# Attention pass of a convolution, attention and MoE block: six PSUM banks for the scores, one for the sums, and K/Q, V and the permuted results in one bank

**Profiler page.** One profiled execution on the slowest core, in us unless ns is written; L12 is line 12 of the kernel. 1 busy time (PEld: TensorE's weight loads), 2 busy tenths in 40 slices (PEclk: granted clock), 3 DMA queues, 4 the chain that ended last, 5 costly groups with the idle time before them and its releaser, 6 DMA issues. The chain is left out here.

```text
span 1561.5 us, 28869 instructions; the slowest of 8 cores (1551.8 to 1561.5 us)
## 1 busy us (share of the span) xinstructions
PE 1422.0 (91%) x10244; PEld 1153.2 (74%) x10244; DVE 1293.3 (83%) x4268; ACT 1069.6 (68%) x1647; POOL 767.6 (49%) x871
## 2 busy tenths in 40 slices
PE   4899999999999999999999999999957599996999
PEld 2688888899889998999999989899945433322333
DVE  6699998999899989999899999999943278876653
ACT  2687877777877887788778787788512277772543
POOL 3788886877688545544454444444323133320000
PEclk9999999999999999999999999999955599996998
DMA  1100000000000000000000000000010000000000
GB/s 50 43 1 1 12 4 1 1 10 7 1 1 7 7 8 1 1 12 8 1 1 10 11 2 1 13 7 2 1 37 1 1 1 1 1 1 0 4 8 11
DMA packets 23659, 11.44 MB, mean 7 GB/s; under 512 B 19185, under 2 KB 23115, under 8 KB 23511
## 3 DMA queue, kind: packets, MB, share of 16 engines
q1 hardware_dynamic: 23516, 9.61, 2.4%
HBM read 4.99 MB, written 1.61 MB: 4 GB/s over the span
## 5 line engine op out<-in xcount | busy, mean ns | idle before, releaser
L503 PEld LDWEIGHTS t_ps<-tab,hx 112*124 112x124 f32 (+1 forms) x7200 | 929.7, 189 | 85.5 <-DVE acc L844 60.1
L503 PE MATMUL t_ps<-tab,hx 112*124 112x116 f32 (+1 forms) x7200 | 952.5, 273 | 37.6 <-DVE acc L844 35.9
L614 ACT ACTIVATE ab<-ring,hat_bias 112x496 f32<-112x496 f32 (+1 forms) x1008 | 628.4, 633 | 214.0 <-PE ring L492 210.6
L844 DVE CUSTOM_DVE_ANT_0 t_ps<-t_ps,hy 124x261 f32<-124x261 f32 (+1 forms) x1600 | 635.2, 457 | 61.8 <-PE t_ps L503 61.5
L492 PE MATMUL ring<-stk,sel 108*112 108x496 f16 (+1 forms) x1008 | 361.0, 359 | 6.1 <-ACT ab L614 3.3
L885 POOL TENSOR_TENSOR dy<-iota_y,py 128x522 f32<-128x522 f32 x224 | 224.6, 1003 | 237.9 <-DVE hx L798 237.9
L798 DVE TENSOR_SCALAR hx<-ab 112x1488 f32<-112x1488 f32 (+1 forms) x336 | 330.1, 982 | 9.7 <-POOL hy L906 7.2
L906 POOL TENSOR_TENSOR hy<-dy,mask 128x522 f32<-128x522 f32 x224 | 212.8, 971 | 168.1 <-DVE hx L798 160.7
L844 DVE DVE_READ_ACCUMULATOR2_ANT acc<- 124x1 f32 (+1 forms) x1600 | 221.4, 138 | 0.0
L492 PEld LDWEIGHTS ring<-stk,sel 108*112 108x112 f16 x1008 | 133.8, 133 | 12.5 <-ACT ab L614 9.6
L1397 ACT ACTIVATE e<-s_ps 128x1024 f32<-128x1024 f32 x98 | 95.0, 1021 | 43.7 <-PE s_ps L1154 43.6
(11 more groups left out here) (168 smaller groups left out, 1078.7 us busy)
## 6 DMA issues: line engine op xcount, KB each, us to landing
stk<-xfr SPq DMA_DIRECT2D x84, 34.9 KB
sel<-in_c_sel_dram SPq DMA_DIRECT2D x1, 850.5 KB
x_in<-in_x_dram SPq DMA_DIRECT2D x6, 128.0 KB, 2.6
s_in<-samp_dram SPq DMA_DIRECT2D x6, 128.0 KB, 3.0
out_dram<-o_sb SPq DMA_DIRECT2D x6, 128.0 KB, 2.0
w<-in_w_dram SPq DMA_DIRECT2D x1, 512.0 KB
samp_dram<-samp SPq DMA_DIRECT2D x4, 124.0 KB
x_in<-in_x_dram SPq DMA_DIRECT2D x2, 224.0 KB, 5.4
```

The costliest lines, as they stand in the source:

```text
L503: i = nc.tensor.matmul(t_ps[0:m, n % 2, p, 0:YC], hx[:, g % 2, first:first + m], tab[:, g * YC:(g + 1) * YC], start=True, stop=True)
L614: nc.scalar.activation(ab[:, v % 2, p, 0:n], bank(t, "px", g, p)[0:KH, 0:n], ACT.Abs, bias=hat_bias[:, 0:1]).then_inc(s_free, 1)
L844: i = V.tensor_tensor_reduce(out=tv, in0=tv, in1=hy[0:m, g % 2, l], scale=1.0, scalar=0.0, op0=ALU.mult, op1=ALU.add, accum_out=acc[0:m, g ...
```

**Timings so far.**

| what | before |
|---|---|
| time, median of 3 runs | 1563.66 us |
| the profiled execution | 1563.32 us |
| its span on the slowest core (core 6) | 1561.5 us |
| PE / DVE / ACT / POOL busy over the span | 91% / 83% / 68% / 49% |
| window 1298.37 to 1324.30 us: PE, DVE, ACT, POOL busy | 24.49, 20.86, 19.43, 8.09 us |
| granted TensorE clock in that window | 1.00 |
| scores matmuls, first to last start | 1245.7 to 1404.6 us |

**Task.**

```python
x = conv_block(x)                      # deformable 3x3 convolution, layer norms, MLP; most of the span
t = x.reshape(B, H * W, 64)            # 3136 tokens of 64 channels for each image
n = layernorm(t)
Q, K, V = n @ Wq.T + bq, n @ Wk.T + bk, n @ Wv.T + bv
scores = einsum('bti,btj->btij', Q, K) / 8    # for each token a 64 x 64 matrix, channel against channel
t = t + einsum('btij,btj->bti', softmax(scores, axis=-1), V)
t = t + moe(layernorm(t))              # top 2 of 8 experts
```

**Change tried.** The scores get a ring of six banks (three halves of two banks) in place of four; a half may be overwritten once the exp three halves back is done, where it was two. The sums get one bank in place of two, so the sums of unit n wait for `y` of unit n-1, where it was `y` of unit n-2. The bank of V and the permuted results now holds K and Q too. So the K and Q projection of group q waits for the V copy of group q-1 and for `attend` of group q-3; V is projected a unit later, after the copies of K and Q; and its copy on ACT comes after the exps of that unit.

```diff
-        s_ps = pb.enter_context(nc.psum_tensor("s_ps", [128, 4, 512], F32))
-        a_ps = pb.enter_context(nc.psum_tensor("a_ps", [128, 2, 512], F32))
+        s_ps = pb.enter_context(nc.psum_tensor("s_ps", [128, 3, 2, 512], F32))
+        a_ps = pb.enter_context(nc.psum_tensor("a_ps", [128, 512], F32))
         mix_ps = pb.enter_context(nc.psum_tensor("mix_ps", [128, 512], F32))
-        kq_ps = pb.enter_context(nc.psum_tensor("kq_ps", [128, GU, 2 * C], F32))
+        kq_ps = mix_ps[:].rearrange("p (g c) -> p g c", c=2 * C)
...
-            def project(q):
+            def project_kq(q):
...
-                    pe.wait_ge(s_u1, NTB)
                     pe.wait_ge(s_nt, 1)
-                wait(pe, s_kqc, q)
+                wait(pe, s_vs, q)
+                wait(pe, s_at, 3 * (q - 2))
                 for k in range(units(q)):
                     first = (q * GU + k) * 4
                     i = mm(kq_ps[:, k, :], nt[:, first:first + 4].rearrange("c r a t -> c (r a t)"), w_qkv[:, 0:2 * C])
                 i.then_inc(s_kq, 1)
-                wait(pe, s_at, 3 * (q - 2))
-                wait(pe, s_vs, q)
+
+            def project_v(q):
+                pe.wait_ge(s_kqc, q + 1)
                 n, first = units(q) * 4, q * GU * 4
                 mm(mix_ps[:, 0:n * 16], w_v[:].rearrange("c h j -> c (h j)"), nt[:, first:first + n, 0, :]).then_inc(s_vt, 1)
...
                 for r in range(4):
+                    half = 2 * n + r // 2
                     if r % 2 == 0:
-                        wait(pe, s_ex, 2 * (n - 1) + r // 2 + 1)
+                        wait(pe, s_ex, half - 2)
...
                 pe.wait_ge(s_ex, 2 * n + 2)
-                wait(pe, s_y, n - 1)
+                wait(pe, s_y, n)
...
             def permute(q):
 
                 pe.wait_ge(s_nd, GU * q + units(q))
-                wait(pe, s_at, 3 * q)
                 pe.wait_ge(s_vs, min(q + 3, NG))
...
                 if c == 0:
-                    pe.wait_ge(s_kqc, NG)
+                    pe.wait_ge(s_at, 3 * NG)
...
                 scores(n)
                 if k == 0 and q + 1 < NG:
-                    project(q + 1)
+                    project_kq(q + 1)
+                if k == 1 and q + 1 < NG:
+                    project_v(q + 1)
                 if n:
                     sums(n - 1)
                 if k == 2 and q >= 1:
                     permute(q - 1)
             sums(NU - 1)
             permute(NG - 2)
+            pe.wait_ge(s_at, 3 * (NG - 1))
             permute(NG - 1)
```

More of the change, by code:

```diff
@@ L1237, in scores @@
                 for r in range(4):
+                    half = 2 * n + r // 2
                     if r % 2 == 0:
-                        wait(pe, s_ex, 2 * (n - 1) + r // 2 + 1)
+                        wait(pe, s_ex, half - 2)
                     rows = slice(32 * r, 32 * (r + 1))
-                    i = mm(s_ps[:, r, :], kst[rows, q % 2, k].rearrange("p h j -> p (h j)"), qd[rows, q % 2, k].rearrange("p t i -> p (t i)"))
+                    i = mm(s_ps[:, half % 3, r % 2, :], kst[rows, q % 2, k].rearrange("p h j -> p (h j)"), qd[rows, q % 2, k].rearrange("p t i -> p (t i)"))
                     if r % 2 == 1:
@@ L1252, in sums @@
                 pe.wait_ge(s_ex, 2 * n + 2)
-                wait(pe, s_y, n - 1)
+                wait(pe, s_y, n)
                 for r in range(4):
-                    i = mm(a_ps[32 * r:32 * (r + 1), n % 2, :], vst[:, q % 2, 4 * k + r].rearrange("p h t s -> p (h t s)"), e_sb[:, n % 2, r, :])
+                    i = mm(a_ps[32 * r:32 * (r + 1), :], vst[:, q % 2, 4 * k + r].rearrange("p h t s -> p (h t s)"), e_sb[:, n % 2, r, :])
                 i.then_inc(s_r, 1)
@@ L1362, in _ @@
                 if t == NTB:
-                    project(0)
+                    project_kq(0)
+            project_v(0)
             for n in range(NU):
@@ L1435, in prepare, with prepare_v @@
                 A(kq[:, p, 0:n, :], kq_ps[:, 0:n, :], ACT.Copy).then_inc(s_kqc, 1)
+            def prepare_v(q):
+                p, n = q % 2, units(q)
                 act.wait_ge(s_vt, q + 1)
@@ L1446, in exps @@
                 wait(act, s_r, n - 1)
-                A(e_sb[:, n % 2, 2 * half:2 * half + 2, :], s_ps[:, 2 * half:2 * half + 2, :], ACT.Exp, scale=0.125).then_inc(s_ex, 1)
+                A(e_sb[:, n % 2, 2 * half:2 * half + 2, :], s_ps[:, (2 * n + half) % 3], ACT.Exp, scale=0.125).then_inc(s_ex, 1)
             def c_copy(c):
@@ L1496, in _ @@
             prepare(0)
+            prepare_v(0)
             for n in range(NU):
@@ L1502, in _ @@
                     prepare(q + 1)
+                if k == 1 and q + 1 < NG:
+                    prepare_v(q + 1)
             for c in range(-1, NTB + 1):
@@ L1592, in collect @@
                 dve.wait_ge(s_r, n + 1)
-                V.tensor_tensor(y_sb[:, n % 2], a_ps[:, n % 2, :].rearrange("p (t i) -> p t i", i=C), over_c(slot[:, 1]), ALU.mult).then_inc(s_y, 1)
+                V.tensor_tensor(y_sb[:, n % 2], a_ps[:].rearrange("p (t i) -> p t i", i=C), over_c(slot[:, 1]), ALU.mult).then_inc(s_y, 1)
                 dve.wait_ge(s_y, n + 1)
```

**Forecast.** The prediction took a ring of waits through PE's fixed order as the bound: 0.53 and 0.58 us more make it 14.1 us, 1.1 us longer, adding 11 us over ten groups. It forecast 1574.5 us, between 1567 and 1582 us.

**After the run.** Slower: a run takes 0.93% more time than it did.

| what | before | after |
|---|---|---|
| time, median | 1563.92 us (4 runs) | 1578.7 us (4 runs) |
| ratio to before, 95% interval | | 1.0093 [1.0073, 1.0113] |
| the profiled execution | 1563.32 us | 1578.31 us |
| its span on the slowest core (core 6 in both) | 1561.5 us | 1576.2 us |
| period of a group, TensorE's clock at 1.00 | 12.96 us | 14.14 us |

The change made the kernel 14.4 us slower. One of the four runs of the changed kernel, at 1595.45 us, had a whole die at a lower clock; the ratio and all that follows go by the other three, with a median of 1578.3 us. In this document groups are numbered from 0, and the period is the time from the start of one K and Q product to the start of the next, read from the timelines.

What follows compares the result with a forecast made beforehand.

Steps and rivals of the forecast that it cites:

- no engine but a ring is the bound: Attention pass: no engine is full; a ring through PE's fixed order, terms adding to 12.98 us, sets the 12.96 us period.
- the six score banks therefore bring nothing: Scores on PE: extra banks act on a wait outside the ring; scores run earlier, but the sums behind them don't.
- K and Q in the place of V, 0.53 us more: Ring on PE: K and Q wait for `u`; their 1.16 us product replaces V's hold-up of about 0.63, 0.53 us more.
- The sums waiting for `y` in a single bank, 0.58 us more: Second unit's sums: they wait until the first `y` is done, 0.69 us after its start, not 0.12: 0.58 us more.
- The new ring of 14.1 us: Attention group: with both grown terms the ring is 14.1 us, 1.1 us longer.
- Moving V to a place with slack: V product on PE: moving it off its spot takes it to one with slack; no size given.
- Ten groups times 1.1 us, hence 11 us: Attention pass: the wait for `u` exists for ten groups, the ring is 1.1 us longer, so 11 us are added.
- the later start of the experts hides behind the norm: After the attention pass: the experts' later start hides behind the norm on DVE; no size given.
- The way to the other side: `attend` done before K and Q product: ring loses V product and wait, about 1 us a group; 1553 us; faster 0.08.

**Why the prediction was right in direction and ring, and short by the clock.**

**The main cause.** The period of a group is set by a ring, a chain of waits that comes back to its start one group later: the K and Q product on TensorE, the last sums of the group before, `y` on DVE, the preparation of the next group, the next `y` and the sums beside it, the third `y`, the write of `u`, and TensorE again. The change makes this ring longer, and the wait for `u` that it puts ahead of the K and Q product lets TensorE's clock fall. At full clock a group takes 14.14 us, where it was 12.96 us: nine groups, 10.6 us. Groups at the lower clock add 8.8 us more on the slowest core. With products of no use filling the wait in the changed kernel, all groups took 14.15 us at a granted clock of 1.00, and the time fell from 1578.3 to 1569.3 us. So the clock was 9.0 us of the 14.4 us, and the longer ring, less what other stretches gave back, the other 5.4 us. The falls came with the shared bank: with K and Q in the bank of V and V a unit later, but four banks for the scores and two for the sums, 25 of 72 groups were longer than the ring at full clock and the kernel took 1581.1 us; in the kernel before with one bank for the sums none was, and it took 1570.95 us.

**That no engine but a ring is the bound, and the six score banks therefore bring nothing: right at full clock.** With four score banks in the changed kernel the period at full clock was 14.14 us as well. What the prediction didn't see is that at the lower clock they do help: the long groups, mostly 14.6 to 16.2 us with six banks, were mostly 16.7 or 18.3 us with four, which is 4.5 us over the nine groups. That kernel took 1587.9 us, 9.6 us more; the rest of this lies behind the pass and is not explained.

**K and Q in the place of V, 0.53 us more: right.** With K and Q in the bank of V, but two banks for the sums and four for the scores, the period at full clock was 13.52 us, 0.56 us above before.

**The sums waiting for `y` in a single bank, 0.58 us more: nearly right.** The kernel before with one sums bank alone had a period of 13.67 us, 0.71 us more, in all 72 groups, and took 1570.95 us. In the changed kernel the sums start 0.83 us after `y` begins, where it was 0.12 us, so 0.71 us there too. The prediction left out the 0.15 us from the end of `y` to the sums' start.

**The new ring of 14.1 us: right.** It measured 14.14 us. The two parts, 0.56 and 0.71 us alone, make 1.18 us together; in the changed kernel the way from the first `y` to the next is 3.90 us, where it was 3.97 us.

**Moving V to a place with slack: right.** In the changed kernel the `y` that follows the preparation starts 0.34 us after `zq`, the preparation's last step, as it did before, so the sums behind V don't hold it up.

**Ten groups times 1.1 us, hence 11 us: the term that was mis-sized.** It took each product at full clock, the 1.00 that the trace of before shows, and had no term for a fall. But the wait for `u` that it forecast itself made TensorE stand still, 2.24 us ahead of each K and Q product that waits, and 42 of 72 groups ran partly at the lower clock. There the scores took 2.09 us for 1.14 and the sums 1.94 us for 1.06. The nine groups measured 135.5 us on average, where 9 x 14.14 is 127.3 us. This step of the sum lacked 8.2 us. With K and Q in the bank of V, and the other banks as before, it lacked more on the slowest core: nine groups of 13.52 us make 121.7 us, and they took 134.0 us.
The section "HAM oscillation — how this bites in real kernels" of the Trainium skill's page "TensorE: Matmul & The Clock Gate" describes such a pattern, where waits between bursts of products, there for DMAs of about 3 to 5 us, throttle the clock again and again. The traces here agree in the pattern, with shorter waits and a DVE result as what is waited for: ten waits of 2.2 us, and granted clocks of 0.70 to 0.89 in the long groups. The Trainium skill's page "TensorE: Matmul & The Clock Gate", under "What's actually happening", shows two states of the clock, 1.2 and 2.4 GHz. The traces here agree: inside a fall the granted clock is 0.50, and the pairs 1.14 and 2.09, 1.06 and 1.94 us are 1.8 times apart, a little less than twice.

**That the later start of the experts hides behind the norm: right, but more was given back than forecast.** The experts' first transposes came 1.1 us ahead of DVE's next norm before, and come 0.2 us behind its start now, since they wait for the last write of `u`; the norm itself runs on, and the gate's first step on DVE starts 3.44 us after the norm's start in both kernels. But from the write of `u` beside the last K and Q product to the end the slowest core took 164.9 us for 169.8 us, 4.9 us less, and the forecast had no such term. The 3.1 us of them that lie behind the norm's start go with the clock: the experts' stage ran at a granted clock of 0.87 on that core, where it was 0.85. Of the 1.8 us ahead of the norm no run isolates the cause; a fall of the clock just behind the last K and Q product, to 0.50 from 1392.5 to 1395.9 us before, has none to match it in the changed kernel. The change edits nothing in the experts but their first wait, and what decides there when the clock rises was not isolated.

**The way to the other side, in which `u` is written ahead of the K and Q product: it didn't come about.** TensorE waited for `u` ten times. Yet the price at full clock was in the order on TensorE, not in the shared bank alone: with the group's last sums moved ahead of the K and Q product, and every bank and wait kept, the period fell to 13.02 us and the kernel took 1565.6 us, 1.0022 [1.0004, 1.0039] of before. It had been expected between 12.0 and 12.8 us; the copies of K and Q on ScalarE, 2.71 us from the product's start to the preparation, then close the ring. With 13.02 us against 12.96 us, with 34 of 72 groups that still ran longer, and with seven runs from 1561.5 to 1570.5 us, this order doesn't beat the kernel before.

On the slowest core the forecast lacked 8.8 us of clock in the nine groups, and it lacked the 4.9 us that came back behind them. These have opposite signs, and so it is in part luck that 1574.5 us came out only 3.8 us below the measured 1578.3 us. As part of the sum it was the clock that failed.

**What to carry to other kernels.**

When buffers are taken from one place for another, write down the ring of waits that sets the period and ask which term each new wait lengthens: here neither freed bank could pay, because the scores weren't in the ring. A wait that makes TensorE stand still in the middle of a dense stretch must be priced twice, once at full clock and once with each product in the ring as long as the lower clock makes it, here 1.8 times. And when a product has to wait for a late result, put work that doesn't need it ahead of the product in the engine's list; one moved line took back 1.12 us of the 1.18 us a group.

**What the runs showed of the hardware that was not expected.**

- The clock fell in kernels with a single wait for `u` in each group of 13 to 14 us at full clock: of 1.3 us (the changed kernel with the last sums ahead of the K and Q product, 34 of 72 groups longer), up to 1.8 us (K and Q in the bank of V, the other banks as before, 25 of 72) and 2.2 us (the changed kernel, 42 of 72). It stayed at 1.00 over the nine groups with one wait of 0.6 us in a group (the kernel before with one bank for the sums), and with one of 0.8 and one of 1.0 us (the changed kernel with products that fill the wait). But just behind the nine groups it fell in the kernel before too, at 1392.5 us on the slowest core, right after a wait of 0.8 us. So the longest wait alone doesn't decide it, and what else does isn't known from these runs.
- More work made the kernel faster: two products added to each of ten groups took 14.7 us off with four score banks and 9.0 us off with six.
- The experts' stage, the same work in every kernel and on every core, took 135.2 to 146.2 us by core and run, in steps: 137.4, 143.0 and 146.1 us before; 136.1, 139.0 and 141.8 us after, to 0.2 us. The time is that of the slowest core, so a step in this stage moves it by several microseconds. The period of a group at a granted clock of 1.00, the same to 0.05 us on eight cores, was the sharper measure of each part.
